# A graph and mixture-of-experts kernel: edges ranked by products on TensorE, and the second ordering's positions taken after the node table

## The chip, the cores and the metric

The program runs on one core of a Trainium2 chip. Its engines are TensorE (PE in the profile), VectorE (DVE), ScalarE (ACT), GpSimd (POOL) and SyncE (SP), each with a queue of its own; they wait for one another on semaphores. The metric is the device time of one execution in microseconds (us).

## The reference, cut to what matters

There are 3125 nodes of 256 features and 50000 edges, given sorted by destination. Two rounds follow one another; each is a graph layer and a feed-forward layer, every one added to x.

```
edge_index = stack([src, dst])
x = x + gnn0(layernorm(x), weight, bias, edge_index, edge_weight)  # segment_sum(messages, dst)
x = x + ffn0(layernorm(x))                     # shared MLP + best two of four experts
x = x + gnn1(layernorm(x), edge_index, ...)    # softmax over the edges of a source, segment_sum(messages, src)
x = x + ffn1(layernorm(x))                     # one expert of 32 for each node
```

The first graph layer sums messages by destination, the second by source. Both need the edges grouped by blocks of 125 nodes (25 blocks), so the kernel works out, for each edge, its place in an order by block of the destination and in another by block of the source.

## The kernel before

**Layout.** The edges lie as 125 partitions by 400 columns (EP, EC). Nodes lie as 25 blocks of 125 rows. An *item* is a group of 256 (first layer) or 128 (second) edges of one block; `item_base`, `item_pair` and `item_first` say, for each item, its block and where in the ordered edge list it starts.

**The prologue.** VectorE does, in this order: copies of keys and payloads (L1189 to L1196); `bucket(0)`, the ordering by destination; `bucket(1)`, the one by source; `norm_stats()` over x and the normed rows (L1269 to L1287); with ScalarE the squares and their sums (L968, L1298), which end in the signal `table0_ready`. At that signal ScalarE issues the write of the node table `table0` (L970).

`bucket(which)` marks the block of every edge: one comparison of the keys with 26 bounds (L1200) and one difference (L1202) give `hot`, 25 blocks of 125 x 400 marks. Then a loop over the 25 blocks: TensorE multiplies the marks of a block with a matrix of ones (L607, the count of a column over all partitions) and with `before` (L608, a triangle of -1, minus the marks in later partitions), each into its own bank of the eight in PSUM; VectorE scans the first over the columns (L1211), carries its end to the next block (L1212), adds the second (L1213), masks the sum with the block's marks (L1216) and adds it to `pos_f` (L1217). The result goes to `pos[which]` (L1219). For the first ordering a flag follows that says whether the edges are already in order by destination (L1221 to L1229, with one product at L883, signal `order_known`). Then the items: counts and their running sums in `blk`, a comparison of all item numbers with 25 running sums on 128 partitions, its sum over the blocks, a product with the steps and again a sum (L1242 to L1246), and from these `item_first`, `item_base` and `item_pair` (signal `items_ready`).

**Behind the table's signal.** VectorE splits the squared norms (L1300 to L1305), prepares the bias (L1309 to L1317), copies the table to a first bf16 part (L1566), waits for the table's write, and then takes remainders and further parts (L1568 to L1571) and clears the sums (L1572). The first edge loop (28 laps) begins at L1324.

**GpSimd** builds constants (L474 to L506), waits for `order_known`, and in `gather0` waits for the table's write; it then gathers rows of the table, 16 gathers a lap into one of three slots `far0` (L537). Behind it comes `scatter(1)`, which writes the payloads of the second ordering to their places (L521), and `gather1`, the gathers of the second graph layer (L560).

**SyncE** loads inputs and weights (L343), waits for `pos_ready` and `order_known`, writes the payloads in the order in which they lie when the edges are already ordered (L450), waits for both item tables, and loads the edges of the items (L406), eight small transfers a slot, behind one register load each.

**TensorE** turns two weights at its start (L589, L594), waits for them on SyncE's loads, and then runs `ranks(0)`, the flag's product and `ranks(1)`.

Of the kernel before, what the change touches and what calls it, by code (L numbers as in the profile page):

```python
# [10 lines left out]
I32 = mybir.dt.int32  # L11


D = 256
NB = 25
BN = 125
# [24 lines left out]
SUM_BANKS = 3  # L41
SC = 8
# [20 lines left out]
START = {"rank_free": 3, "hot_n0_ready": 1, "nd_read": 1, "sum_read0": SUM_BANKS, "hot_n_ready": 1, "ad_copied": 1,  # L63
# [62 lines left out]
def gnn_moe_kernel(nc, x, src, dst, edge_weight, g0_w, g0_b, sW1, sb1, sW2, sb2, sW3, sb3, eW1, eb1, eW2, eb2,  # L126
# [7 lines left out]
    with ctx:  # L134
        def sb(name, shape, dt=F32):
            return ctx.enter_context(nc.sbuf_tensor(name, shape, dt))
# [33 lines left out]
        bounds = sb("bounds", [128, NB + 1])  # L170
# [10 lines left out]
        ends = sb("ends", [128, NB + 1])  # L181
        blk = [sb(f"blk{i}", [128, NB + 1]) for i in range(5)]
        pool_mark = sb("pool_mark", [1, 2])
        marks = sb("marks", [128, 20])
        blk_i = [sb(f"blk_i{i}", [128, NB], I32) for i in range(2)]
# [28 lines left out]
        pos_f, pos_v, incl = cut(EC, EP), cut(EC, EP), cut(EC)  # L214
        item_ge = cut(NIMAX * NB).rearrange("p (i h) -> p i h", h=NB)
        ge = rows[0:EP, :, :].rearrange("p b f -> p (b f)")[:, 0:(NB + 1) * EC // 2].bitcast(BF16)
        ge = ge.rearrange("p (h t) -> p h t", t=EC)
        hot = acc[0:EP, 0:NB * EC // 2].bitcast(BF16)
        hot3 = hot.rearrange("p (h t) -> p h t", t=EC)
# [16 lines left out]
        late = sb("late", [128, 2 * 2500])  # L236
        hot_w = late[:, 0:T0 * BN].rearrange("p (j n) -> p j n", n=BN)
# [49 lines left out]
        def cut_late(*shape):  # L287
# [8 lines left out]
            if len(shape) == 3:  # L296
# [22 lines left out]
                 "dve_step keys_ready hot_ready rank_mm rank_free pos_ready items_ready staged_0 staged_1 "  # L319
# [153 lines left out]
        def _(pool):  # L473
# [9 lines left out]
            pool.iota(bounds[:, :], [[BN, NB + 1]], base=0, channel_multiplier=0, allow_small_or_imprecise_dtypes=True)  # L483
# [22 lines left out]
            pool.tensor_copy(ident_b[:, :], ident[:, :]).then_inc(S["consts"], 1)  # L506

# [18 lines left out]
            def gather0():  # L526
# [15 lines left out]
                for n in range(3):  # L542
                    slot_rows(n, 16 * IPH0)
# [39 lines left out]
        def _(pe):  # L583
# [13 lines left out]

            def ranks(which):

                pe.wait_ge(S["hot_ready"], which + 1)  # L600
                with pe.Fori(0, NB // CH) as i:
                    for c in range(CH):
                        a, b = bank[2 * (c % 4)], bank[2 * (c % 4) + 1]

                        pe.wait_ge(S["rank_free"], i * CH + c + which * NB + (3 if c == 0 else 0))
                        r = hot[:, bass.ds((i * CH + c) * EC, EC)]
                        pe.matmul(a[:, 0:EC], ones_b[:, :], r, start=True, stop=True)  # L607
                        pe.matmul(b[0:EP, 0:EC], before[:, :], r, start=True, stop=True).then_inc(S["rank_mm"], 1)  # L608
# [523 lines left out]
        def _(dve):  # L1132
# [64 lines left out]
            do(dve.memset(ends[:, 0:1], 0.0))  # L1197

            def bucket(which):
                do(tt(ge, key[which].unsqueeze(1).to_broadcast([EP, NB + 1, EC]),  # L1200
                      bounds[0:EP, :].unsqueeze(2).to_broadcast([EP, NB + 1, EC]), ALU.is_ge))
                tt(hot3, ge[:, 0:NB, :], ge[:, 1:NB + 1, :], ALU.subtract).then_inc(S["hot_ready"], 1)  # L1202
                do(dve.memset(pos_f, 0.0))
                with dve.Fori(0, NB // CH) as i:
                    own.enter(i, 4 * CH)
                    for c in range(CH):
                        a, b = bank[2 * (c % 4)], bank[2 * (c % 4) + 1]
                        h = i * CH + c
# [753 lines left out]
```

## Time and profile before

| what | value |
| --- | --- |
| median of 3 runs | 3282.23 us (3281.31 to 3292.15) |
| profiled execution | 3287.54 us, its span 3285.8 us |
| TensorE busy | 2240.5 us, 68% |
| VectorE busy | 1944.1 us, 59% |
| GpSimd busy | 1450.6 us, 44% |
| ScalarE busy | 1229.7 us, 37% |
| mean granted TensorE clock | 0.773 |

The profiled execution is one of its own, 5.3 us above the median of the runs. Its span is the time from the first to the last instruction; 1.7 us lie around it. A busy share is a mean over all stages; which engine sets the time has to be read stage by stage. In rows of a timeline the first number is the start in us from the span's start, the second the length in us; the bracket behind tells how long the engine had been idle and what ended that.

### The profile page before, as it was taken

To read this page: it belongs to the slowest core of one execution; us is meant where nothing else is said; L and a number is where in the kernel's file an instruction comes from. 1 tells how busy PE (TensorE), PEld (TensorE's weight loads), DVE (VectorE), ACT (ScalarE), POOL (GpSimd) and SP (SyncE) were. 2 spreads that over 40 slices of the span, in tenths; PEclk is the share of its full clock that TensorE was granted. 3 is DMA by queue.
4 is the path that set the end of the run, shared out by engine and by line. 5 is a ranking of instruction groups with operands and counts; after the bars stand their busy time and mean duration, and the time that the engine had idled before them with its cause. 6 is when DMAs were issued, how large, how long until landed. Compare 5 with 4: busy or idle time off the path is not lost. (4 is left out here: it accounts for less than half of the span.)

```text
span 3285.8 us, 47942 instructions
## 1 busy us (share of the span) xinstructions
PE 2240.5 (68%) x11103; PEld 1537.5 (47%) x11104; DVE 1944.1 (59%) x6891; ACT 1229.7 (37%) x3341; POOL 1450.6 (44%) x1370
## 2 busy tenths in 40 slices
PE   1010288878862405896468888888888784999996
PEld 0000166556541303563345565666655553666664
DVE  6888466666658595224357777777776667222221
ACT  0000366666631121111146666666665552211220
POOL 1000677777768888777544444444444330000000
PEclk8555589899976756777667778787777766999998
DMA  2000244443471000000122222222223553000001
GB/s 55 10 0 15 79 104 104 101 103 99 104 66 25 2 2 3 3 2 3 39 68 62 61 65 66 65 68 66 59 66 61 53 53 65 1 0 0 0 0 39
DMA packets 147814, 151.07 MB, mean 46 GB/s; under 512 B 97655, under 2 KB 117383, under 8 KB 147716
## 3 DMA queue, kind: packets, MB, share of 16 engines
q0 software_dynamic: 58112, 126.92, 19.0%
q1 hardware_dynamic: 80230, 14.78, 2.4%
q10 hardware_dynamic: 9374, 8.39, 0.9%
q14 instruction: 76, 0.62, 0.1%
q8 instruction: 22, 0.36, 0.0%
HBM read 138.01 MB, written 10.92 MB: 45 GB/s over the span
## 5 line engine op out<-in xcount | busy, mean ns | idle before, releaser
L560 POOL DMA_INDIRECT work<-table_gnn,work x496 | 469.7, 947 | 636.6 <-PE bank L636 443.5
L537 POOL DMA_INDIRECT work<-table_gnn,pay x448 | 441.7, 986 | 513.1 <-DMA table_gnn<-rows 338.9
L521 POOL DMA_INDIRECT edges_by_src<-stage_pay,stage_pos x400 | 528.3, 1321 | 121.8 <-issue 112.4
L636 PE MATMUL bank<-work 128*125 128x260 f32 x992 | 382.3, 538 | 2.4 <-DVE work L1520 1.7
L1527 DVE TENSOR_REDUCE work<-bank 125x4 f32<-125x512 f32 x496 | 326.2, 688 | 91.7 <-PE bank L729 86.0
L671 PE MATMUL bank<-work,late 128*125 128x257 f32 x896 | 268.9, 430 | 50.2 <-DVE rows L1360 30.1
L636 PEld LDWEIGHTS bank<-work 128*125 128x125 f32 x992 | 244.1, 264 | 65.0 <-DVE work L1520 2.1
L729 PE MATMUL bank<-work,sel_head 12*125 12x128 bf16 x1984 | 253.8, 266 | 2.4 <-ACT work L938 1.1
L729 PEld LDWEIGHTS bank<-work,sel_head 12*125 12x125 bf16 x1984 | 184.6, 165 | 149.6 <-issue 123.9
L716 PE MATMUL bank<-pay,ident_b 125*125 125x512 bf16 x496 | 239.8, 504 | 20.9 <-ACT pay L1015 20.4
L1042 ACT ACTIVATE work<-work 128x65 f32<-128x65 f32 x992 | 243.4, 333 | 0.0
L938 ACT ACTIVATE work<-bank 125x512 bf16<-125x512 f32 (+2 forms) x226 | 137.1, 666 | 257.2 <-PE bank L761 197.5
L1352 DVE CUSTOM_DVE_ANT_0 bank<-work,bank 128x256 f32<-128x256 f32 x448 | 191.5, 430 | 69.0 <-DMA work<-table_gnn,pay 57.9
L761 PE MATMUL bank<-ident,work 125*128 125x125 f32 x200 | 32.7, 323 | 285.3 <-issue 121.7
L660 PE MATMUL bank<-acc_all,tmp_all 125*128 x896 | 174.8, 290 | 74.1 <-DVE pay L1352 72.9
L1062 ACT ACTIVATE work<-bank,b_s 128x375 f32<-128x375 f32 (+1 forms) x160 | 83.4, 521 | 358.4 <-PE bank L861 358.4
L671 PEld LDWEIGHTS bank<-work,late 128*125 128x125 f32 x896 | 171.0, 211 | 91.3 <-issue 44.3
L861 PE MATMUL bank<-work,acc_all 128*128 128x375 f32 (+1 forms) x640 | 212.4, 454 | 0.0
L876 PE MATMUL bank<-tmp_all,work 128*125 128x256 f32 x800 | 178.8, 382 | 6.5 <-DVE work L1919 6.5
L1919 DVE TENSOR_TENSOR work<-work,bank 128x375 f32<-128x375 f32 (+1 forms) x160 | 76.9, 481 | 155.7 <-ACT work L1062 153.7
L761 PEld LDWEIGHTS bank<-ident,work 125*128 125x128 f32 x200 | 27.2, 167 | 291.1 <-issue 122.1
L876 PEld LDWEIGHTS bank<-tmp_all,work 128*125 128x125 f32 x800 | 148.1, 188 | 32.7 <-DVE work L1919 7.9
(430 smaller groups left out, 4047.4 us busy)
## 6 DMA issues: line engine op xcount, KB each, us to landing
work<-table_gnn,work POOLq DMA_INDIRECT x496, 2.8
work<-table_gnn,pay POOLq DMA_INDIRECT x448
edges_by_src<-stage_pay,stage_pos POOLq DMA_INDIRECT x400, 2.6
pay<-edges_by_dst SPq DMA_DIRECT2D x224, 4.0 KB
table_gnn<-rows ACTq DMA_DIRECT2D x1, 3222.7 KB
table_gnn<-rows ACTq DMA_DIRECT2D x1, 3137.2 KB
x_rows<-in_x_dram SPq DMA_DIRECT2D x1, 3125.0 KB
out_dram<-x_rows SPq DMA_DIRECT2D x1, 3125.0 KB
```

The lines of the kernel that those rows point to most:

```text
L521: pool.indirect_dma_start(out=buckets[which], out_offset=bass.IndirectOffsetOnAxis(ap=stage_pos[par][:, c:c + 1], axis=0), in_=stage_pay[p ...
L537: pool.indirect_dma_start(out=far0[slot][:, j, 0:S0], out_offset=None, in_=table0, in_offset=bass.IndirectOffsetOnAxis(ap=ebuf0[slot].bitc ...
L560: pool.indirect_dma_start(out=far1[slot][:, j, 0:S1], out_offset=None, in_=table1, in_offset=bass.IndirectOffsetOnAxis(ap=ebuf[slot].bitca ...
L636: mm = pe.matmul(bank[6 + k][0:BN, 0:SA], hot_e[slot][:, j, :], far1[slot][:, j, 0:SA], start=(jj == 0), stop=(jj == SUB - 1))
L671: mm = pe.matmul(bank[5 + (u * IPH0 + k) % SUM_BANKS][0:BN, 0:S0], hot_w[:, j, :], far0[slot][:, j, 0:S0], start=(jj == 0), stop=(jj == SU ...
L716: pe.matmul(bank[TOP_BANKS[j % 4]][0:BN, :].rearrange("p (h e) -> p h e", h=H), ident_b[0:BN, 0:BN], pen[par][:, j * 128:(j + 1) * 128].un ...
L729: mm = pe.matmul(bank[TOP_BANKS[j % 4]][0:BN, h * 128:(h + 1) * 128], sel_head[:, h, :], adT[:, j * 128:(j + 1) * 128], start=False, stop= ...
L861: mm = pe.matmul(t[:, 0:n], W1_s[:, k, m * 128:(m + 1) * 128], xT[:, k, c0:c0 + n], start=(k == 0), stop=(k == 1))
L876: pe.matmul(t[0:BN, 0:D], hid_sel[:, m, b * BN:(b + 1) * BN], W2_s[:, m, :], start=(m == 0), stop=False)
L1042: last = act.activation(part, part, ACT.Copy, scale=ad[3][:, j, h:h + 1])
L1352: dve.tensor_tensor_reduce(out=near, in0=far0[slot][:, j, 0:D], in1=near, scale=1.0, scalar=0.0, op0=ALU.mult, op1=ALU.add, accum_out=gram ...
L1527: dve.tensor_reduce(tile_max[slot][:, j, :], bank[TOP_BANKS[j % 4]][0:BN, :].rearrange("p (h e) -> p h e", h=H), AX.X, ALU.max).then_inc(S ...
```

## The change

Marks: instead of the two wide instructions, VectorE works out the number of the block by a multiplication, a rounding and a correction on 400 columns, and compares it with each of the 25 numbers, one instruction a block (`block_hots`). Both orderings have their own marks, the second in `late`.

Totals: TensorE adds all 25 blocks' counts into one bank (`block_totals`): a product with a shifted matrix `col` puts block h's column counts in row h, and again in row 32 + h. One scan over 57 rows serves all blocks (`block_heads`), in place of 25. The running sums before each block come from a product with a triangle (`block_bases`); sums are split into a low byte and the rest, so that bf16 holds them exactly (`block_carry`).

Ranks: per block, TensorE now adds the product with `before` and one with `row_b` and the carries in the same bank, so that the bank holds the finished place; six banks are used in turn. VectorE copies it into `pos_f` where the block's marks say so (`copy_predicated`, in `positions`).

Items: comparisons on 25 partitions and two f32 products with ones replace the wide ones (`item_tables`, `items`).

Order: VectorE runs marks, heads and carries of both orderings, then the statistics and the table up to `table0_ready`, then `positions(0)`, the flag, both item tables and `positions(1)`, and only then the split of the norms and what follows. GpSimd builds the new constant tables behind the old constants, and waits for the second positions ahead of the third slot's first gathers.

```diff
+RANK_BANKS = 6
+HI = 32
+KH = HI + NB
...
+            def table(ins):
+
+                ins.then_inc(S["tables"], 1)
+                made[0] += 1
+                pool.wait_ge(S["tables"], made[0])
+
+            made = [0]
+            table(pool.memset(col, 0.0))
+            table(pool.memset(tri, 1.0))
+            table(pool.memset(row_sel, 0.0))
+            table(pool.memset(tri[HI:KH, :], 256.0))
+            pool.memset(col[:, NB - 1:NB], 1.0)
+            pool.memset(col[:, HI + NB - 1:HI + NB], 1.0)
+            table(pool.affine_select(out=row_sel, in_=row_sel, compare_op=ALU.not_equal, fill=1.0,
+                                     base=0, pattern=[[-1, NB]], channel_multiplier=1))
+            table(pool.affine_select(out=row_sel, in_=row_sel, compare_op=ALU.not_equal, fill=256.0,
+                                     base=-HI, pattern=[[-1, NB]], channel_multiplier=1))
+            for part in (tri[0:HI, 0:HI], tri[HI:KH, 0:HI]):
+                table(pool.affine_select(out=part, in_=part, compare_op=ALU.is_ge, fill=0.0,
+                                         base=-1, pattern=[[1, HI]], channel_multiplier=-1))
+            table(pool.tensor_copy(row_b, row_sel.unsqueeze(2).to_broadcast([KH, NB, BN])))
+            table(pool.tensor_copy(tri_b[:, 0:HI], tri[:, 0:HI]))
+            table(pool.tensor_copy(tri_b[:, HI:KH], tri[:, 0:NB]))
...
+                    if n == 2:
+                        pool.wait_ge(S["pos_ready"], 2)
...
+            def block_totals(which):
+
+                to = bank[(0, 7)[which]]
+                for h in range(NB):
+                    pe.wait_ge(S["hot_ready"], which * NB + h + 1)
+                    mm = pe.matmul(to[0:KH, 0:EC], col[:, NB - 1 - h:NB - 1 - h + KH], hot[which][:, h, :],
+                                   start=(h == 0), stop=(h == NB - 1))
+                mm.then_inc(S["total_mm"], 1)
+
+            def block_bases(which):
+
+                pe.wait_ge(S["heads_ready"], which + 1)
+                pe.matmul(bank[(0, 7)[which]][0:KH, EC:EC + 2], tri_b[:, 0:KH], heads_b[which], start=True, stop=True)\
+                    .then_inc(S["base_mm"], 1)
+
             def ranks(which):
 
...
+                pe.wait_ge(S["carry_ready"], which + 1)
+                for h in range(NB):
+                    g = which * NB + h
+                    to = bank[1 + g % RANK_BANKS]
+                    pe.wait_ge(S["rank_free"], g + 1)
+                    pe.matmul(to[0:EP, 0:EC], before[:, :], hot[which][:, h, :], start=True, stop=False)
+                    pe.matmul(to[0:EP, 0:EC], row_b[:, h, :], carry[which], start=False, stop=True).then_inc(S["rank_mm"], 1)
+
+            def item_tables(which):
+
+                pe.wait_ge(S["ge_ready"], which + 1)
+                for w in range(2):
+                    mm = pe.matmul(bank[(0, 7)[which]][:, w * NIMAX:w * NIMAX + NIS[which]], ones_row[0:NB, 0:128],
+                                   ge[which][:, w, 0:NIS[which]], start=True, stop=True)
+                mm.then_inc(S["item_mm"], 1)
...
+            pe.wait_ge(S["tables"], 11)
+            for which in range(2):
+                block_totals(which)
+            for which in range(2):
+                block_bases(which)
             ranks(0)
             pe.wait_ge(S["misplaced_ready"], 1)
-            pe.matmul(bank[0][:, 0:1], ones_b[:, :], misplaced_b[:, :], start=True, stop=True).then_inc(S["misplaced_mm"], 1)
+            pe.matmul(bank[0][:, 500:501], ones_b[:, :], misplaced_b[:, :], start=True, stop=True).then_inc(S["misplaced_mm"], 1)
+            item_tables(0)
+            item_tables(1)
             ranks(1)
...
-            do(dve.memset(ends[:, 0:1], 0.0))
-
-            def bucket(which):
...
+
+            def block_hots(which):
+
+                blk = blk_f[which]
+                do(ts(blk, key[which], 1.0 / BN, -0.6, ALU.mult, ALU.add))
+                do(ts(blk_i, blk, 0.0, None, ALU.max))
+                do(dve.tensor_copy(blk, blk_i))
+                do(stt(blk_r, blk, -float(BN), key[which], ALU.mult, ALU.add))
+                do(stt(blk, blk_r, float(BN), blk, ALU.is_ge, ALU.add))
+                for h in range(NB):
+                    ts(hot[which][:, h, :], blk, float(h), None, ALU.is_equal).then_inc(S["hot_ready"], 1)
+
+            def block_heads(which):
+
+                G = GS[which]
+                cum, (total_v, have, _, _, _), (i0, i1, i2) = totals[which], one[which], one_i[which]
+                do(dve.memset(heads_b[which], 0.0))
+                dve.wait_ge(S["total_mm"], which + 1)
+                do(dve.tensor_tensor_scan(cum, bank[(0, 7)[which]][0:KH, 0:EC], ones_row[0:KH, :], 0.0, ALU.add, ALU.mult))
+                ts(total_v, cum[:, EC - 1:EC], 1.0, None, ALU.mult)
+                do(ts(i0, cum[:, EC - 1:EC], 1.0, None, ALU.mult))
+                ts(i1[0:NB, :], i0[0:NB, :], 255, None, ALU.bitwise_and)
+                ts(i1[HI:KH, :], i0[HI:KH, :], 8, None, ALU.arith_shift_right)
+                do(ts(i2, total_v, float(G - 1), None, ALU.add))
+                do(ts(i0, i2, LOG_GS[which], None, ALU.arith_shift_right))
+                do(dve.tensor_copy(have, i0))
+                dve.tensor_copy(heads_b[which][0:NB, 0:1], i1[0:NB, :])
+                dve.tensor_copy(heads_b[which][HI:KH, 0:1], i1[HI:KH, :])
+                dve.tensor_copy(heads_b[which][0:NB, 1:2], have[0:NB, :]).then_inc(S["heads_ready"], 1)
+
+            def block_carry(which):
+
+                NI, G = NIS[which], GS[which]
+                cum, (total_v, have, base, past, spare), ci = totals[which], one[which], carry_i[which]
+                heads = bank[(0, 7)[which]][0:KH, EC:EC + 2]
+                dve.wait_ge(S["base_mm"], which + 1)
+                ts(base, heads[:, 0:1], 1.0, None, ALU.mult)
+                ts(past, heads[:, 1:2], 1.0, None, ALU.mult)
+                do(stt(spare, have, float(G), total_v, ALU.mult, ALU.subtract))
+                do(tt(past, past, have, ALU.add))
+                do(ts(ci, cum, base, None, ALU.add))
+                ts(ci[0:NB, :], ci[0:NB, :], 255, None, ALU.bitwise_and)
+                ts(ci[HI:KH, :], ci[HI:KH, :], 8, None, ALU.arith_shift_right)
+                do(dve.memset(carry[which], 0.0))
+                do(dve.tensor_copy(carry[which][0:NB, :], ci[0:NB, :]))
+                dve.tensor_copy(carry[which][HI:KH, :], ci[HI:KH, :]).then_inc(S["carry_ready"], 1)
+                ts(ge[which][:, 0, 0:NI], item_no[0:NB, 0:NI], past[0:NB, :], None, ALU.is_ge)
+                ts(ge[which][:, 1, 0:NI], item_no[0:NB, 0:NI], past[0:NB, :], spare[0:NB, :], ALU.is_ge, ALU.mult)\
+                    .then_inc(S["ge_ready"], 1)
+                do(dve.memset(pos_f[which], 0.0))
+
+            def positions(which):
+
+                for h in range(NB):
+                    g = which * NB + h
+                    dve.wait_ge(S["rank_mm"], g + 1)
+                    dve.wait_ge(S["rank_free"], g + RANK_BANKS)
+                    dve.copy_predicated(pos_f[which], hot[which][:, h, :].bitcast(I16), bank[1 + g % RANK_BANKS][0:EP, 0:EC])\
+                        .then_inc(S["rank_free"], 1)
+                dve.wait_ge(S["rank_free"], which * NB + NB + RANK_BANKS)
+                dve.tensor_copy(pos[which][:, :], pos_f[which]).then_inc(S["pos_ready"], 1)
+
+            def order():
+
+                do(dve.tensor_copy(next_f[:, :], next_i[:, :]))
+                tt(pos_v[:, 0:EC - 1], key[0][:, 0:EC - 1], key[0][:, 1:EC], ALU.is_gt)
+                do(tt(pos_v[:, EC - 1:EC], key[0][:, EC - 1:EC], next_f[:, :], ALU.is_gt))
+                do(dve.tensor_reduce(misplaced[:, :], pos_v, AX.X, ALU.max))
+                dve.tensor_copy(misplaced_b[:, :], misplaced[:, :]).then_inc(S["misplaced_ready"], 1)
+
+            def order_of_all():
+
+                dve.wait_ge(S["misplaced_mm"], 1)
+                dve.tensor_copy(misplaced_i[:, :], bank[0][:, 500:501]).then_inc(S["order_known"], 1)
+
+            def items(which):
+
                 G, NI = GS[which], NIS[which]
...
+                nos, starts = item_no[:, 0:NI], item_f[:, 0:NI]
+                found = bank[(0, 7)[which]]
+                dve.wait_ge(S["item_mm"], which + 1)
+                do(stt(starts, nos, float(G), found[:, NIMAX:NIMAX + NI], ALU.mult, ALU.subtract))
...
-            bucket(0)
-            bucket(1)
+            for which in range(2):
+                block_hots(which)
+            for which in range(2):
+                block_heads(which)
+            for which in range(2):
+                block_carry(which)
...
+            positions(0)
+            order()
+            items(0)
+            order_of_all()
+            items(1)
+            positions(1)
```

## Rows read from the trace of the kernel before

**Rows 1.** Waits of GpSimd's queue, 340 to 1000 us: releaser, us, times, longest.

```profile
POOL work L537 <- DMA table_gnn<-rows: 338.9, 1, 338.9
...
POOL work L537 <- PE bank L671: 41.0, 20, 11.1
```

**Rows 2.** The same view from 960 to 1700 us.

```profile
POOL work L560 <- DMA table_gnn<-rows: 30.5, 1, 30.5
```

**Rows 3.** Busy time by engine in the second ordering's stretch, granted clock, DMA.

```profile
161.50:265.00 103.50, 18.46 (x50) 7.79 (x50) 89.60 (x128) 0.00 (x0) 0.00 (x0) 0.50 0.00 0
```

**Rows 4.** Timeline of VectorE behind the orderings: start, us, instruction, idle before.

```profile
283.27 8.26 DVE L1269 BATCH_NORM_STATS2 stats<-x_rows  x25 [0.34 <-DVE item_base L1256]
...
317.23 0.18 DVE L1300 COPY sc<-rows 125x25 f32<-125x25 f32 x1
...
349.66 6.85 DVE L1568 TENSOR_TENSOR rows<-rows,acc_all 125x6425 f32<-125x6425 f32 x1 [22.99 <-DMA table_gnn<-rows]
356.55 3.64 DVE L1569 CAST acc_all<-rows 125x6425 bf16<-125x6425 f32 x1
```

**Rows 5.** Timeline of VectorE in the orderings.

```profile
11.65 0.37 DVE L1189 CAST work<-work 125x400 f32<-125x400 int32 x1 [10.41 <-POOL ident_b L506]
11.93 0.36 DVE L1190 CAST work<-work 125x400 f32<-125x400 int32 x1
...
44.48 1.05 DVE L1211 TENSOR_TENSOR_SCAN work<-bank,ends,ones_row 128x400 f32<-128x400 f32 x1 [12.88 <-PE bank L608]
...
45.84 0.57 DVE L1213 TENSOR_TENSOR work<-work,bank 125x400 f32<-125x400 f32 x1
46.57 0.57 DVE L1216 TENSOR_TENSOR work<-work,acc_all 125x400 f32<-125x400 f32 x1 [0.16 <-DVE work L1213]
47.18 0.57 DVE L1217 TENSOR_TENSOR work<-work 125x400 f32<-125x400 f32 x1
...
133.11 0.18 DVE L1234 TENSOR_SCALAR blk_i<-blk 128x25 int32<-128x25 f32 x1
...
159.20 0.28 DVE L1248 TENSOR_SCALAR item_first<-item_f 128x224 int32<-128x224 f32 x1
```

**Rows 6.** Timeline of TensorE in the first ordering.

```profile
43.49 0.51 PE L607 MATMUL bank<-acc_all,ones_b 125*128 x1 [0.66 <-ACT rw_T L938]
...
60.27 0.54 PE L608 MATMUL bank<-acc_all,before 125*125 x1
60.60 0.54 PE L607 MATMUL bank<-acc_all,ones_b 125*128 x1
...
63.91 0.34 PE L607 MATMUL bank<-acc_all,ones_b 125*128 x1 [1.10 <-DVE work L1213]
64.08 0.33 PE L608 MATMUL bank<-acc_all,before 125*125 x1
```

**Rows 7.** Busy time by engine in two short stretches of it.

```profile
60.00:62.00 2.00, 2.00 (x7) 1.12 (x8) 1.29 (x3) 0.00 (x0) 0.00 (x0) 0.50 0.00 0
63.00:65.00 2.00, 0.51 (x2) 0.15 (x2) 1.78 (x4) 0.00 (x0) 0.00 (x0) 0.89 0.00 0
```

**Rows 8.** The page's costliest groups, the f32 products of L671.

```profile
L671 PE MATMUL bank<-work,late 128*125 128x257 f32 x896 | 268.9, 430 | 50.2 <-DVE rows L1360 30.1
```

**Rows 9.** Timeline of GpSimd.

```profile
5.73 1.99 POOL L495 TENSOR_SCALAR_AFFINE_SELECT sel_exp<-sel_exp 32x2048 bf16<-32x2048 bf16 x1
...
350.48 9.57 POOL L537 DMA_INDIRECT work<-table_gnn,pay  x1 [338.87 <-DMA table_gnn<-rows]
360.35 10.26 POOL L537 DMA_INDIRECT work<-table_gnn,pay  x1 [0.30 <-issue]
370.91 0.95 POOL L537 DMA_INDIRECT work<-table_gnn,pay  x1 [0.30 <-issue]
```

**Rows 10.** Waits of SyncE's queue up to 300 us.

```profile
SPq L449 <- DMA edges_by_dst<-pay: 7.4, 1, 7.4
```

**Rows 11.** Timeline of SyncE's queue.

```profile
288.21 170.74 SPq L406 DMA_DIRECT2D pay<-edges_by_dst  x48
```

More of the change, by code:

```diff
@@ L11 @@
 I32 = mybir.dt.int32
+I16 = mybir.dt.int16
 D = 256
@@ L169, in gnn_moe_kernel @@
         ones_row = sb("ones_row", [128, EC])
-        bounds = sb("bounds", [128, NB + 1])
         item_no = sb("item_no", [128, NIMAX])
@@ L180, in gnn_moe_kernel @@
         pos = [sb("pos0", [EP, EC], I32), sb("pos1", [EP, EC], I32)]
-        ends = sb("ends", [128, NB + 1])
-        blk = [sb(f"blk{i}", [128, NB + 1]) for i in range(5)]
         pool_mark = sb("pool_mark", [1, 2])
         marks = sb("marks", [128, 20])
-        blk_i = [sb(f"blk_i{i}", [128, NB], I32) for i in range(2)]
         item_base = [sb(f"item_base{i}", [128, NIS[i]]) for i in range(2)]
@@ L213, in gnn_moe_kernel @@
         key = [cut(EC, EP), cut(EC, EP)]
[L214 to L219, printed above, removed]
+        pos_v = cut(EC, EP)
+        blk_f, blk_r = [cut(EC, EP) for _ in range(2)], cut(EC, EP)
+        blk_i = cut(EC, EP, I32)
+        totals = [cut(EC, KH) for _ in range(2)]
+        carry_i = [cut(EC, KH, I32) for _ in range(2)]
+        one = [[cut(1, KH) for _ in range(5)] for _ in range(2)]
+        one_i = [[cut(1, KH, I32) for _ in range(3)] for _ in range(2)]
+        heads_b = [cut(1, KH, BF16) for _ in range(2)]
+        ge = [cut(2 * NIMAX, NB).rearrange("p (w i) -> p w i", w=2) for _ in range(2)]
+        col = cut(42, EP, BF16)
+        tri = cut(KH + 1, KH)
+        tri_b = cut((KH + 1) // 2, KH, BF16)
+        row_sel = cut(NB, KH)
+        at[0] = max(at[0], 2 * T0 * SP)
+        pos_f = [cut(EC, EP) for _ in range(2)]
+        carry = [cut(EC // 2, KH, BF16) for _ in range(2)]
+        row_b = cut(NB * BN // 2 + 1, KH, BF16)[:, 0:NB * BN].rearrange("p (h m) -> p h m", m=BN)
+        hot = [acc[0:EP, 0:NB * EC // 2].bitcast(BF16).rearrange("p (h t) -> p h t", t=EC)]
         at[0] = 0
@@ L236, in gnn_moe_kernel @@
         late = sb("late", [128, 2 * 2500])
+        hot.append(late[0:EP, 0:NB * EC // 2].bitcast(BF16).rearrange("p (h t) -> p h t", t=EC))
         hot_w = late[:, 0:T0 * BN].rearrange("p (j n) -> p j n", n=BN)
@@ L482, in _ @@
             pool.memset(ones_b[:, :], 1.0)
-            pool.iota(bounds[:, :], [[BN, NB + 1]], base=0, channel_multiplier=0, allow_small_or_imprecise_dtypes=True)
             pool.iota(item_no[:, :], [[1, NIMAX]], base=0, channel_multiplier=0, allow_small_or_imprecise_dtypes=True)
@@ L596, in _ @@
             pe.wait_ge(S["w_turn"], 1)
-            def ranks(which):
[L600 to L608, printed above, removed]
+            def block_totals(which):
[9 more added lines that the diff above has]
+                    .then_inc(S["base_mm"], 1)
+            def ranks(which):
+                pe.wait_ge(S["carry_ready"], which + 1)
[11 more added lines that the diff above has]
+                mm.then_inc(S["item_mm"], 1)
             def turn0(n, slot, half):
@@ L1248, in bucket @@
+            def items(which):
+                G, NI = GS[which], NIS[which]
+                nos, starts = item_no[:, 0:NI], item_f[:, 0:NI]
+                found = bank[(0, 7)[which]]
+                dve.wait_ge(S["item_mm"], which + 1)
+                do(stt(starts, nos, float(G), found[:, NIMAX:NIMAX + NI], ALU.mult, ALU.subtract))
                 do(ts(item_first[which][:, :], starts, float(E), None, ALU.min))
-                do(ts(item_base[which][:, :], item_base[which][:, :], float(NB - 1), None, ALU.min))
+                do(ts(item_base[which][:, :], found[:, 0:NI], float(NB - 1), None, ALU.min))
```

49 lines of the change are left out of this document (2 added, 47 removed).

## The prediction

> **What bounds the kernel now.** The program is one core working through stages, so I asked first which stage can still move the end. The waits on GpSimd's queue [rows 1] answer it: its first gather of node rows for the first graph layer stands 338.9 us behind the write of the node table, and after that start GpSimd is held by others for 41.0 us (by TensorE's sums) in some 600. So the first tenth of the span is a prologue in which the gathers don't run, and the first edge loop is then paced by gathers and sums together. Behind the loop GpSimd's scatter of the second ordering and the dense stage run side by side; the second layer's first gather waits for the second table, not for the scatter [rows 2]. Scatter and dense stage both begin where the first edge loop ends, so no later stage waits for anything that is fixed to the start of the program: a prologue that is shorter by d should make the program shorter by d.
>
> Second, what fills the prologue. In the second ordering's stretch VectorE is busy 89.60 of 103.50 us, TensorE 18.46 and GpSimd 0 [rows 3]. The order of VectorE's queue is the order of the prologue: ordering by destination, its item table, ordering by source, its item table, and only at 283.27 us the statistics of x; the table is ready at 317.23, its write is what the gather waits for, and VectorE itself goes on at 349.66, when the write has landed [rows 4]. The table needs nothing of the two orderings. So the sum is made on VectorE's queue: from its start to the 6.85 us subtraction at 349.66, behind which the order of work is the same in both kernels.
>
> **The change, part by part.** Prices of VectorE instructions, from [rows 5]: 400 columns from one SBUF operand 0.37 us, 0.40 with the wait behind it, 0.28 from start to start when no wait stands between; two operands of 400 columns, 0.61 from start to start; a scan of 400 columns out of PSUM 1.05, 1.09 with the wait; an instruction of some 25 columns 0.21; one of 224 columns 0.31.
>
> *Block marks.* Per ordering the two wide instructions of L1200 and L1202 go; three one-operand and two two-operand instructions come (3 x 0.40 + 2 x 0.61 = 2.4) and 25 comparisons with a constant. These are unseen here; between 0.28 and 0.50 each (one operand fast, or at the rate of two), I take 0.29, the nearest row: 9.7 us an ordering. Both orderings end near 14.7 + 19.4 = 34 us, at worst near 44. This costs nothing as long as TensorE can't start before 43.49, where its first rank product starts, behind weights that SyncE loads and that don't change [rows 6].
>
> *Totals.* 50 products of 400 columns follow on TensorE. [...] All slow would be 16.7 us, all fast 8.5; I take a slow start of some 15 products, 11 us: end at 54.5.
>
> *Heads and carries.* Heads: one scan and ten small instructions, 1.09 + 10 x 0.21 = 3.2; the first ordering's hide behind the second's totals, the second's don't: 57.7. Carries, per ordering: four small, seven of 400 columns (0.40), two of 224: 0.84 + 2.8 + 0.62 = 4.3 (5.8 if the integer forms go at the two-operand price); two of them: 66.3. There the statistics start, instead of at 283.27: **217.0 us earlier**. What has gone are 50 rounds of scan, add, mask and sum, and the wide item comparisons.
>
> *Statistics to table.* 283.27 to 317.23, 34.0 us [rows 4], unchanged: table ready at T = 100.3.
>
> *What now stands between table and subtraction.* Before, 32.4 us passed there (349.66 - 317.23), of which 23.0 were idle behind the write [rows 4]. Now VectorE does there: positions of the first ordering, 25 predicated copies from PSUM. No such copy is in the trace. Its bounds are a one-operand instruction (0.40) and the scan out of PSUM (1.09, the dearest of 400 columns); its shape, one mask and one source, is that of the two-operand instructions, so I take 0.62: 15.5, plus 0.4 for the cast. TensorE needs 2 x 0.33 = 0.67 a block at the low clock, with six blocks in banks beforehand, 19 x 0.67 = 12.7: covered, though it would bind if the copies were cheap. Then the order test (three small, two of two operands) 1.9; TensorE's flag product and two f32 item products, 0.43 each for 257 columns at the mean clock [rows 8], with the way there and back 1.5, for which VectorE waits; the first item list, nine instructions at 0.31, 2.8, the flag 0.2, the second list, seven, 2.2; the second ordering's positions 15.9; and the work that stood there before, 317.23 to 326.67 (349.66 - 22.99), 9.4. Sum 49.8 against 32.4: **17.4 us back**. Of the 32 us of the table's write all is now covered by work, and 17.4 us of work stick out.
>
> *GpSimd and SyncE.* Eleven table builds on GpSimd follow the constants; at 1.99 us for 2048 columns [rows 9] the widest, 3125 columns, is 3.0 and all some 6: 11.6 to 18, long before 43.49. SyncE's payload write now waits for the order flag, near T + 22, beside the table's write, and the first item loads wait for it: 7.4 us for the write [rows 10], 5 of register loads (283.27 to 288.21 [rows 4, 11]), and until a slot of eight loads has landed I guess 7 more, no row having it. The first gather comes near T + 42, not with the table's landing. On its engine only the other gathers queue behind it. It costs little: in the trace the first two gathers took 9.57 and 10.26 us instead of 0.95 and the first ended with VectorE's cast (350.48 + 9.57 = 360.05 against 356.55 + 3.64) [rows 4, 9], so until the casts are over, T + 71 now, a gather that starts early gets nowhere. GpSimd will by then have done three to six instead of two, worth 0 to 5 us, of which I take 1. Slot two also waits for the second positions, T + 42: over in time.
>
> [...]
>
> **Sum.** -217.0 + 17.4 - 1 = -200.6. The profiled execution took 3287.54 us (span 3285.8, 1.7 around it): 3086.9. The runs' median, 3282.23, lies 5.3 lower: 3081.6 for a median. I say **3083**, a little above, since more of the open prices can turn out high than low. A change of 0.3%, 10 us, is about what a measurement of this kernel can tell from none.
>
> **The rivals.**
> *Dear copies.* A predicated copy with a 16-bit mask at the scan's 1.09: 50 x 0.47 = 24 more, 3107. For: it reads PSUM and a mask, and must leave what is not marked. Against: two operands, one of them in PSUM, take 0.57 here, as from SBUF [rows 5]. 14 in 100.
> *Late items.* The payload write shares the 16 DMA engines with the table's write and lands after it, T + 40; loads as above, first gather near T + 52, or T + 72 if both crawl. For: the two are in flight together for the first time. Against: some 32 + 7 us one after the other is the worst that the two durations give. Up to T + 71 the casts hide it; at T + 72 two gathers done and 1.25 each are missing, some 5 us: 3088. 10 in 100.
> *Held builds.* GpSimd's builds are held, as its gathers were, until VectorE pauses after the marks: 34 + 6 = 40, no loss, or with slow marks 44 + 6 = 50, 6.6 later than 43.5: 3090. 8 in 100. [...]
> *Not faster: positions that swallow the gain.* One mechanism: the copies are so slow that 50 of them cost 200 us more, at 0.62 + 4.0 = 4.6 us each; from there on it decides, and at 5 us each the time is 3083 + 50 x 4.4 = 3303. Against: the scan, the dearest here, is 2.6 ns a column, and this is 11.5. 2 in 100.
> *The gain isn't passed on.* The saved 200 us come back where something downstream waits for work that starts elsewhere; only the second scatter runs on its own, and it had ended 30.5 us before the gather that follows it [rows 2]; were it to bind, it too starts with the loop's end. 2 in 100, near no change.
>
> **How the numbers follow.** My forecast, with errors of some 12 us in its terms, holds 64 in 100; the three rivals that are still far below before hold 32, the other two 4. Bounds: all products fast (-2.5), copies at TensorE's fast pace, 0.40 (-11), a lead of the gathers of 5 (-4): 3065. All slow (+5.7), integer forms at the high price (+3), builds (+6.6), dear copies (+24): 3122. For 8 in 10: 3062 to 3120; 3065 and 3122 would need every term at the same end, but the edge loops may shift by a few us of their own. Faster 0.96, same 0.02, slower 0.02.
>
> **What would show it.** Totals starting near 43.5 and ending by 55; the statistics starting near 66; the table's write at 100; 25 copies spaced 0.6 behind it, no idle of 23 us before L1568's counterpart, which starts near 150; the first gather near 143, and two to four long ones among the first; from there every stage the same length. I am wrong if copies are spaced over 1 us, if the statistics start after 75, or if a later stage changes its length by more than 10: then something in the loops, not the prologue, has moved.

## The result and the profile after

The kernel after takes 3184.18 us (median of 4 runs, 3175.3 to 3196.53) against 3282.97 (4 runs) for the kernel before: ratio 0.9696, 95% interval 0.9658 to 0.9734. It is faster by 99 us; 200 were forecast. The profiled execution took 3186.66 us, its span 3184.9.

The prologue gave nearly what was forecast; more than half of it was lost again in the second layer's edge loop. The view by source line, of the second layer's gathers, shows where. Its columns are the shortest, middle and longest duration in ns, then the first and the last start. After:

```profile
L598 POOL DMA_INDIRECT work<-table_gnn,work x496: 940/946/1107, 1434.3 to 2617.3; - x166
```

Before:

```profile
L560 POOL DMA_INDIRECT work<-table_gnn,work x496: 940/946/1117, 1647.0 to 2722.0; - x166
```

The same view of the first layer's gathers, after and before:

```profile
L573 POOL DMA_INDIRECT work<-table_gnn,pay x448: 942/946/10261, 149.9 to 763.0; - x150
L537 POOL DMA_INDIRECT work<-table_gnn,pay x448: 940/946/10260, 350.5 to 965.5; - x150
```

The second loop starts 212.7 us earlier and ends 104.7 earlier: 1183.0 us from the first gather to the last instead of 1075.0, with the same 496 gathers of the same length. The stages in one table (us; the first row ends at the start of the subtraction at 349.66 of [rows 4] and of its counterpart L1675, the others lie between gathers of these views):

| stage | before | after | difference |
| --- | --- | --- | --- |
| start to subtraction | 349.7 | 161.9 | -187.7 |
| to the first layer's last gather | 615.8 | 601.1 | -14.7 |
| to the second layer's first gather | 681.5 | 671.3 | -10.2 |
| to the second layer's last gather | 1075.0 | 1183.0 | +108.0 |
| to the end | 563.8 | 567.6 | +3.8 |

What VectorE waited for in the second edge loop (releaser, us in total, times, longest), after:

```profile
DVE work L1634 <- PE bank L788: 108.0, 209, 2.9
DVE work L1567 <- issue: 75.3, 60, 5.2
DVE work L1439 <- issue: 65.7, 19, 6.2
DVE acc_all L1648 <- PE bank L695: 54.6, 59, 1.7
DVE work L1594 <- DMA work<-table_gnn,work: 54.6, 25, 15.4
```

Before, the counterparts:

```profile
DVE work L1487 <- DMA work<-table_gnn,work: 85.9, 44, 25.3
DVE work L1527 <- PE bank L729: 84.9, 163, 2.9
DVE work L1460 <- issue: 46.3, 60, 0.9
DVE acc_all L1541 <- PE bank L636: 35.4, 59, 1.7
...
DVE work L1332 <- issue: 12.2, 19, 0.7
```

"Issue" is time in which the engine waited for nothing that the profile shows. On the loop's first two lines (L1439 and L1567) it grew by 53.5 and 29.0 us, 82.5 in all. Its longest stretch went from under 1 us to over 5, and the waits for gathers shrank: VectorE itself is late. On L1439 it is so at the head of 18 of the 19 turns, all but the first, the one that no jump back leads to. VectorE's timeline shows one of these, at the head of a turn of three laps:

```profile
1750.84 0.69 DVE L1634 TENSOR_REDUCE work<-bank 125x4 f32<-125x512 f32 x1 [0.54 <-PE bank L788]
1754.70 0.17 DVE L1439 TENSOR_TENSOR work<-item_base,work 128x8 f32<-128x8 f32 x1 [3.17 <-issue]
1757.04 0.17 DVE L1567 TENSOR_SCALAR work<-a_src 125x4 f32 x1 [2.17 <-issue]
```

The two laps between show 0.75 us ahead of L1567 and nothing ahead of L1439. The DMA view has two queues of a kind that the kernel doesn't issue, `instruction` (packets, MB, share). One of them, q8, has 23 packets (22 before), 5 of them in this loop (4 before). The other is q14. From 1741 to 1760 us, around this one turn:

```profile
q14 instruction: 4, 0.03, 0.6%
```

In narrower windows they stand alone, starting at 1744.2, 1751.9, 1754.4 and 1757.0: the last two start 0.3 us or less ahead of the two late instructions. Which packet an instruction waits for isn't shown. In the whole execution, after:

```profile
q14 instruction: 167, 1.37, 0.1%
```

and before:

```profile
q14 instruction: 76, 0.62, 0.1%
```

In the second edge loop alone, from the first gather to the last, after and before:

```profile
q14 instruction: 96, 0.79, 0.2%
q14 instruction: 5, 0.04, 0.0%
```

They are 8.2 KB each: with 19 turns, some 4.8 packets a turn that weren't there. The change touches no line of this loop. What it moved is its place: counted in the two built programs, the loop is 278 instructions of VectorE in both, and starts at instruction 1949 before and 1990 after, because VectorE's prologue has 41 instructions more (its two loops of 68 gave way to straight code). TensorE's code ahead of the loop grew too, by 112.

### The profile page after: what moved, and what is told of

It reads as the page before. It is cut to its first block and busy times, and to the rows that moved or that the text cites. A ratio compares the mean times of both kernels' runs of the same rounds, so it can differ in the third digit from the quotient of the medians.

```text
span 3184.9 us, 47466 instructions
## 1 busy us (share of the span) xinstructions
PE 2302.3 (72%) x11163; PEld 1564.7 (49%) x11164; DVE 1786.8 (56%) x6768; ACT 1231.1 (39%) x3341; POOL 1464.3 (46%) x1382
## 5 line engine op out<-in xcount | busy, mean ns | idle before, releaser
L695 PE MATMUL bank<-work 128*125 128x260 f32 x992 | 394.2, 551 | 2.4 <-DVE work L1627 1.7
L788 PEld LDWEIGHTS bank<-work,sel_head 12*125 12x125 bf16 x1984 | 198.3, 177 | 162.5 <-issue 145.4
L788 PE MATMUL bank<-work,sel_head 12*125 12x128 bf16 x1984 | 270.2, 279 | 2.1 <-ACT work L1004 1.1
L775 PE MATMUL bank<-pay,ident_b 125*125 125x512 bf16 x496 | 252.1, 529 | 21.4 <-ACT pay L1081 21.0
L1081 ACT ACTIVATE pay<-bank 125x512 bf16<-125x512 f32 x124 | 67.3, 594 | 254.4 <-PE bank L685 254.4
```

The source lines that it names most:

```text
L695: mm = pe.matmul(bank[6 + k][0:BN, 0:SA], hot_e[slot][:, j, :], far1[slot][:, j, 0:SA], start=(jj == 0), stop=(jj == SUB - 1))
L775: pe.matmul(bank[TOP_BANKS[j % 4]][0:BN, :].rearrange("p (h e) -> p h e", h=H), ident_b[0:BN, 0:BN], pen[par][:, j * 128:(j + 1) * 128].un ...
L788: mm = pe.matmul(bank[TOP_BANKS[j % 4]][0:BN, h * 128:(h + 1) * 128], sel_head[:, h, :], adT[:, j * 128:(j + 1) * 128], start=False, stop= ...
```

## The experiments

The theory: the loop's time goes with the place of its code on VectorE, and at the new place every turn of it waits for packets of q14. Rivals: TensorE's code, or something in the data, GpSimd or the clock. Do-nothing instructions move code without touching work: waits on a semaphore long reached, two in one instruction. On VectorE they stand where it waits for the first gather of the layer anyway.

**dve_pad64**

```
             local_nodes1(1, 1, 0)
+            for _ in range(128):
+                dve.wait_ge(S["dense_left"], 1)
             dve.wait_ge(S["got_0"], 16 * T)
```

> The kernel after, with 64 do-nothing instructions (waits on a semaphore that has long been reached) put into VectorE's code just before the wait for the first gather of the second edge loop; nothing else moves. Theory A (the place of VectorE's code: the body of its second edge loop, 278 instructions, starts at its instruction 1990 instead of 1949 and at this place every turn of three laps fetches it again, some 5 packets of 8 KB and two stalls of 3.2 and 2.2 us, 19 times): the loop starts at 2054, every turn's fetch goes away, the instruction queue falls from 167 to about 76 packets, the time from 3184 to 3085 (3075 to 3100). Theory B (TensorE's code, 112 instructions later than before, is what is fetched again, and VectorE only waits for it): no change, 3184, 167 packets. Theory C (the loop is longer because of its data, GpSimd or the clock, not because of code): no change, 3184; packets may change without the time.

What Theory A says of the kernel after is measured there, but for one thing: no trace shows what a packet holds, so that the packets bring the loop's own code is the author's reading. 96 packets in 19 turns are 5 a turn. In 18 of the turns VectorE stands idle for 3.2 to 6.2 us ahead of L1439 and for 2.1 to 5.2 ahead of L1567. Of the 36 starts behind these waits 29 come 0.03 to 0.36 us after the start of a packet of q14, the other seven 2.6 to 3.1 after one.

Ratio to before 0.9376 (0.9352 to 0.9401), 77 packets, 6 of them in the second edge loop. On 3282.97 us that is 3078. Its waits of VectorE in the second loop are again those of before:

```profile
DVE work L1567 <- issue: 46.3, 60, 0.9
...
DVE work L1439 <- issue: 12.6, 19, 0.7
```

Its gathers:

```profile
L598 POOL DMA_INDIRECT work<-table_gnn,work x496: 940/946/1166, 1445.7 to 2517.5; - x166
```

64 instructions that do nothing take 105 us off by the two ratios (3.2% of the time before), and 90 to 95 against the medians of dve_pad128 and pe_pad144 below, which were taken beside it.

**dve_pad128** (the same with 256 waits)

> As the run with 64, but with 128 do-nothing instructions, so the loop starts at VectorE's instruction 2118. [...] Theories B and C: 3184, 167 packets.

By the theory this asks after how many instructions the place repeats. After 128: the loss is back. Only after 256: the loop lies elsewhere and is most likely fast, near 3085 with 76 packets.

0.9649 (0.9626 to 0.9672), 168 packets: the loss is back, and with it the answer that the place repeats after 128 instructions. The second loop takes 1181.4 us (1183.0 in the kernel after). Theories B and C have 3184 here too, but dve_pad64 spoke against both: 3078 where they had 3184.

**pe_pad144** (288 such waits ahead of `turn(0, 0)` on TensorE)

> The kernel after, with 144 do-nothing instructions in TensorE's code ahead of its second edge loop instead, so that this loop starts at its instruction 1840, as far into a block of 256 (and of 128) as the 1584 of the kernel before; VectorE's code is left where it is. Theory A: no change, 3184 and 167 packets. Theory B: 3085 and about 76 packets. Theory C: 3184.

0.9666 (0.9638 to 0.9694), 167 packets, the same as after. TensorE's place is not it. The 144 instructions brought one packet more on q8 (24 for 23), of 16.4 KB, and none on q14.

**before_pad41** (the kernel before, with 82 waits at the same spot)

> The kernel before, with 41 do-nothing instructions in VectorE's code ahead of the second edge loop, which puts the loop at instruction 1990, exactly where it lies in the kernel after. Theory A: the kernel before takes the loss too: 3282 + 100 = 3382 (3370 to 3395), the packets rise from 76 to about 167, the second edge loop from 1075 to about 1180 us. Theories B and C: 3282 and 76 packets.

1.0267 (1.0243 to 1.0291), 167 packets, and the second loop, from the first gather to the last, takes 1181.1 us:

```profile
L560 POOL DMA_INDIRECT work<-table_gnn,work x496: 943/949/1193, 1654.7 to 2835.8; - x166
```

The kernel before, with its own orderings, loses 106 us in this loop, and 88 in the whole by the ratio (0.0267 of 3310.62, the median before beside it; the medians differ by 93). The change's content has no part in it.

**dve_pad22** and **dve_pad106** (44 and 212 waits) ask how wide the bad stretch is. A narrow one, that ends less than 22 places from 70, leaves both fast, at 0.938 of the kernel before with 77 packets; Model H is a wide one.

> The kernel after with 22 do-nothing instructions ahead of the second edge loop: the loop starts at VectorE's instruction 2012, place 92 in blocks of 128. Known so far: places 6 and 29 are fast, place 70 is slow (three kernels). [...] Model H (the slow stretch is wide, for example half of all places): 0.967 and 167 packets.

> The same with 106 do-nothing instructions: the loop starts at 2096, place 48 in its block, 22 below the slow place 70. [...] Model H: 0.967 and 167 packets here or at place 92, or at both.

0.9401 (0.9364 to 0.9437) with 77 packets and 0.9369 (0.9323 to 0.9416) with 78: both good. All kernels of this study by the loop's place (its first instruction, the remainder by 128):

| kernel | start | place | second loop, us | packets |
| --- | --- | --- | --- | --- |
| dve_pad64 | 2054 | 6 | 1071.8 | 77 |
| rows125 (below) | 2054 | 6 | 1086.0 | 77 |
| alt_bank (below) | 2054 | 6 | 1085.5 | 77 |
| positions_first (below) | 2055 | 7 | 1091.9 | 77 |
| before | 1949 | 29 | 1075.0 | 76 |
| front87 (below) | 2077 | 29 | 1078.7 | 77 |
| dve_pad106 | 2096 | 48 | 1081.3 | 78 |
| after | 1990 | 70 | 1183.0 | 167 |
| before_pad41 | 1990 | 70 | 1181.1 | 167 |
| pe_pad144 | 1990 | 70 | 1185.0 | 167 |
| dve_pad128 | 2118 | 70 | 1181.4 | 168 |
| dve_pad22 | 2012 | 92 | 1085.5 | 77 |

The bad stretch is narrower than the 44 places between 48 and 92. How wide it is, and why it lies there, is not shown.

**front87** moves both loops, with 87 instructions ahead of the first

```
             local_nodes0(1, 1, 0)
+            for _ in range(174):
+                dve.wait_ge(S["parts_ready"], 1)
             own_norms(0, 0)
```

> The kernel after with 87 do-nothing instructions ahead of the FIRST edge loop instead, none ahead of the second: the first loop starts at VectorE's instruction 571 and the second at 2077, which are, counted in blocks of 128, the places 59 and 29 that both loops have in the kernel before. Theory A (place in blocks of 128): the second loop is as fast as before (1075 us, 5 packets in it), and the first loop gives back the 15 us that the kernel after had over the kernel before in it: 3103 + 15 = 3118, 76 packets. If the 15 us of the first loop come from something else than place (transfers, order of items): 3103. If place doesn't matter but only that something moved: between the two, no rule.

0.9418 (0.9389 to 0.9448), 77 packets. The second loop is good, as its place says. The first takes 615.5 us from the subtraction to its last gather, as before (615.8; 626.1 in before_pad41, at the same place), against 601.1 to 608.1 in the kernel after and the seven others that have it at the same place (100) and start its gathers at about 150 us. So place moves this loop too. VectorE's waits in it agree: front87 and the kernel before have an "issue" wait that the kernel after, dve_pad64 and positions_first don't show (before_pad41 has 9.2 us of it):

```profile
DVE bank L1459 <- issue: 12.5, 8, 1.9
DVE pay L1352 <- issue: 8.9, 7, 1.6
```

That all 14.7 us are place isn't shown: in positions_first, at place 100 but with gathers that start only 10.6 us behind the subtraction, the stage takes 612.9. Packets don't tell here: this loop has 482 instructions, and it fetches 53 packets in the kernel before, the kernel after and front87 alike.

**rows125**, in dve_pad64, goes to the other surprise, the rank products (below)

```
-        carry = [cut(EC // 2, KH, BF16) for _ in range(2)]
+        carry = [cut(EC // 2, EP, BF16) for _ in range(2)]
-        row_b = cut(NB * BN // 2 + 1, KH, BF16)[:, 0:NB * BN]...
+        row_b = cut(NB * BN // 2 + 1, EP, BF16)[:, 0:NB * BN]...
+            table(pool.memset(row_b, 0.0))
-            table(pool.tensor_copy(row_b, ...
+            table(pool.tensor_copy(row_b[0:KH, :, :], ...
...
-            pe.wait_ge(S["tables"], 11)
+            pe.wait_ge(S["tables"], 12)
```

> The kernel with 64 do-nothing instructions ahead of the second edge loop (dve_pad64), and in it the second rank product with as many rows as the first: carries and row selector have 125 partitions instead of 57, the added rows zero (one more memset in GpSimd's table build). Theory D (the weight load of a product waits until the product before it is through, because the two have different row counts, 125 and 57): the rank products come every 0.34 us instead of 0.52, the copies that follow them every 0.69 instead of 1.04, positions of each ordering 17 us instead of 21 and 23, so 8 to 11 us less: 3103 to 3094. Rival E (it is because two products in a row add into one bank): spacing stays 0.52, 3103.

The products start 0.37 and 0.34 us apart, those of the kernel after 0.52 (rows below): as Theory D has it, not Rival E.

**alt_bank**, in dve_pad64 (shortened: the numbering of the banks and the waits and signals are left out)

```
+  for h0 in range(0, NB, 2):
+      for h in pair: pe.matmul(bank of h, before, hot[which][:, h, :], start=True, stop=False)
+      for h in pair: pe.matmul(bank of h, row_b[:, h, :], carry[which], start=False, stop=True)
```

> dve_pad64 with the rank products in another order: of two blocks first the two products of 125 rows into two banks, then the two of 57 rows into the same two banks, so that no two products in a row go into one bank; nothing else changes. Rival E (same bank in a row): every product comes 0.34 us after the last, copies every 0.69, 3103 to 3094. Theory D (different row counts): only every second transition (125 to 125, 57 to 57) has its load hidden, spacing 0.34 and 0.52 by turns, 0.43 in the mean, copies every 0.86, about 4 us less than dve_pad64: 3099. A clock or transfer cause: 0.52 everywhere, 3103.

A pair of products takes 0.855 us, 0.43 a product (rows below): again as Theory D has it.

The weight loads of the kernel after, on TensorE's timeline, one every 0.52 us, each 0.18 long and 0.34 behind the end of the one before it, about a product's time at the granted 0.50 (0.33 in [rows 6]):

```profile
105.00 0.18 PEld L658 LDWEIGHTS bank<-acc_all,before 125*125 125x125 bf16 x1 [0.34 <-DVE work L1320]
105.52 0.18 PEld L659 LDWEIGHTS bank<-work 57*125 57x125 bf16 x1 [0.34 <-issue]
106.04 0.18 PEld L658 LDWEIGHTS bank<-acc_all,before 125*125 125x125 bf16 x1 [0.34 <-issue]
```

The products of rows125:

```profile
101.22 0.58 PE L659 MATMUL bank<-acc_all,before 125*125 125x400 bf16 x1
101.59 0.54 PE L660 MATMUL bank<-work 125*125 125x400 bf16 x1
101.93 0.58 PE L659 MATMUL bank<-acc_all,before 125*125 125x400 bf16 x1
```

0.37 and 0.34 apart, in the same bank, still at a granted 0.50 (101 to 104 us): the load is hidden. L660's runs from 101.26 to 101.49, under the product that started at 101.22. The weight loads of alt_bank, where a row is a pair of loads of the same kind, the second of them under a running product:

```profile
102.25 0.29 PEld L659 LDWEIGHTS bank<-acc_all,before 125*125 125x125 bf16 x2 [0.57 <-DVE work L1324]
103.10 0.29 PEld L662 LDWEIGHTS bank<-work 57*125 57x125 bf16 x2 [0.57 <-issue]
```

A pair every 0.855 us, 0.43 a product, as one exposed and one hidden load give (0.18 + 2 x 0.34 = 0.86). In these runs different row counts (125 and 57) exposed the load, at 0.52 us a product; the shared bank, with equal row counts in rows125, did not. The subtraction starts at 153.4 and 154.7 us instead of 162.8, 9 and 8 us earlier. In the whole it can't be told: 0.9393 (0.9369 to 0.9418) and 0.9403 (0.9368 to 0.9438) against 0.9376. The first gather waits for the payload and the item loads, 149.5 and 149.9 us against 151.0.

**positions_first**, in dve_pad64

```
             positions(0)
+            positions(1)
             order()
             items(0)
             order_of_all()
             items(1)
-            positions(1)
```

(and `ranks(1)` behind `ranks(0)` on TensorE.)

> dve_pad64 with one part of the change undone: the positions of the second ordering stand right after those of the first, ahead of the order flag and the item tables, on VectorE and on TensorE. Theory F (the item tables feed the first gather, and the second ordering's positions, 23 us, are then ahead of them): first gather 23 us later (150 to 173), the rest 15 to 23 us later, 3103 to 3118 to 3126. Rival (the first gather waits for the scattered payload in any case, which does not move): 3103.

0.9427 (0.9394 to 0.946). The first gather starts at 175.9 us instead of 151.0, the last of the layer at 778.2 instead of 764.6. So the positions of the second ordering, put last, are worth 14 us at the end of the first loop; over the whole the medians differ by 0.5% (17 us), with intervals that overlap by little.

## Why the prediction was wrong

**The step that failed** is "from there every stage the same length", in its first form "no later stage waits for anything that is fixed to the start of the program". Its reason, that no transfer or semaphore ties a later stage to the start, is contradicted by no wait row. What it left out: the length of the prologue in instructions sets where the loops behind it lie. The second edge loop went from 1075.0 to 1183.0 us. Of the 108, 82.5 are the two "issue" waits on VectorE. Of the rest, the wait rows above give 11: waits for TensorE's products grew by 23 and 19 us, at a granted clock of 0.71 in the loop instead of 0.75, and waits for gathers fell by 31. Of the other 14, 4 are busy time (763.9 against 760.1 us); the remainder lies in gaps that these rows don't list.

With the loop moved by 64 instructions the time is 3078 on the scale of the forecast, which was 3083. That it is so near is in part luck: in the profile of dve_pad64 the subtraction starts 12.7 us later than the forecast has it (162.8 against 150.1), and the first loop is 14.0 shorter than before (601.8), which no term had.

The prediction's own line "if a later stage changes its length by more than 10: then something in the loops, not the prologue, has moved" came true to the word. So did its sign "copies are spaced over 1 us": about half of the 50 copies are 1.04 apart.

**The prologue, term by term.** VectorE's timeline after:

```profile
65.36 0.75 DVE L1370 BATCH_NORM_STATS2 stats<-x_rows  x2 [0.36 <-DVE work L1312]
...
99.13 9.75 DVE L1320 COPY_PREDICATED work<-acc_all,bank 125x400 f32<-125x400 int16 x14
109.29 0.60 DVE L1320 COPY_PREDICATED work<-acc_all,bank 125x400 f32<-125x400 int16 x1 [0.41 <-PE bank L659]
110.33 0.60 DVE L1320 COPY_PREDICATED work<-acc_all,bank 125x400 f32<-125x400 int16 x1 [0.44 <-PE bank L659]
...
120.36 0.37 DVE L1323 CAST pos<-work 125x400 int32<-125x400 f32 x1
...
129.08 6.24 DVE L1320 COPY_PREDICATED work<-late,bank 125x400 f32<-125x400 int16 x9
...
151.92 0.58 DVE L1323 CAST pos<-work 125x400 int32<-125x400 f32 x1
...
161.92 6.85 DVE L1675 TENSOR_TENSOR rows<-rows,acc_all 125x6425 f32<-125x6425 f32 x1
```

- *Marks hidden, totals 11 us, heads and carries:* right. TensorE's timeline has the totals from 44.43, behind the same weights as [rows 6], to 54.77, 10.3 us (the forecast's 16.7 all slow and 8.5 all fast are 50 times the 0.33 and the 0.17 from start to start in [rows 6], at the granted 0.50 and in the stretch at 0.89 of [rows 7]):

```profile
44.43 6.11 PE L641 MATMUL bank<-acc_all,work 125*57 125x400 bf16 x25 [0.31 <-ACT rw_T L1004]
50.38 4.39 PE L641 MATMUL bank<-late,work 125*57 125x400 bf16 x25
```

- *Statistics at 66.3, table at 100.3:* 65.36 and 99.13.
- *Positions, 25 copies at 0.62, TensorE "covered" at 0.67 a block:* mis-sized, and the overlap fails. A copy takes 0.60 us, 0.70 from start to start while banks are full. But a block costs TensorE 1.04, because the two products' weights have 125 and 57 rows and neither load is hidden (0.52 a product), and the copies, once the banks filled ahead are used up, wait 0.44 each. The two runs of copies took 21.2 and 22.8 us instead of 15.5 each, 13.0 too little. That is all of the miss between table and subtraction: 62.8 us against 49.8.
- *Item tables and order flag, some 9 us:* 8.7 (120.36 to 129.08).
- *First gather near 143, two to four long gathers:* 149.94, and three. What the early start is worth stays open (front87 above speaks for little, positions_first for more than the 1 us put on it); GpSimd's timeline after, with the counterparts of the long gathers in [rows 9]:

```profile
149.94 1.12 POOL L573 DMA_INDIRECT work<-table_gnn,pay  x1 [130.06 <-DMA pay<-edges_by_dst]
...
157.83 3.90 POOL L573 DMA_INDIRECT work<-table_gnn,pay  x1 [0.30 <-issue]
162.04 10.26 POOL L573 DMA_INDIRECT work<-table_gnn,pay  x1 [0.30 <-issue]
172.60 10.26 POOL L573 DMA_INDIRECT work<-table_gnn,pay  x1 [0.30 <-issue]
```

The two gathers of 10.26 us lie beside two-operand subtractions as well as casts (162.04 to 172.30: subtraction to 168.77, cast from 168.80 to 172.44), so the prediction's reading, that casts hold them, is too narrow.

So start to subtraction gave 187.7 us, nearly all of the shortfall by the one term, and the first loop added 14.7, which no step had.

**The rivals.** Dear copies: not so, 0.60 us, though the copies were slow for TensorE's sake. Late items: the gathers came 7 us late, under the casts. Held builds: GpSimd's last table was ready at 19.9 us. The hold seems to have gone the other way: VectorE's first instruction below, of two operands, started while GpSimd built its widest table (15.86 to 18.98) and ended 0.44 us behind it; the second is its twin for the other ordering. It cost nothing, since VectorE later waits 14.82 us for the totals (at 50.65).

```profile
15.86 3.12 POOL L540 CAST work<-work 57x3125 bf16<-57x3125 f32 x1
...
16.38 3.04 DVE L1271 SCALAR_TENSOR_TENSOR work<-work 125x400 f32<-125x400 f32 x1
...
28.20 0.57 DVE L1271 SCALAR_TENSOR_TENSOR work<-work 125x400 f32<-125x400 f32 x1
```

"The gain isn't passed on" came nearest to what happened, for half of the gain, but by a mechanism that it didn't name.

**Open.** From the first layer's last gather to the second's first it is 671 us in four kernels, 668 in positions_first and 678 to 684 in the other seven, without regard to the places looked at here. So the 10.2 us there are not explained, nor the spread of 20 us in the second loop among the good places. That the packets of q14 bring the loop's own code again is argued from place, packets and jumps back; the runs show the place and the cost (1181 to 1185 us against 1072 to 1092).

## What to carry to other kernels

When a change adds or removes instructions ahead of a long loop, look at that loop's length first, and at the packets of the instruction queue within it: "issue" waits at the head of each turn, with such packets beside them, can mean that the code moved, not the work. Before a change is judged by its time, run it once with some dozens of do-nothing instructions ahead of the loop, in a wait that is there anyway. Here products that follow one another with weights of equal row count hid their loads (0.35 us a product against 0.52), so zero rows were cheaper than a short weight (9 us in the prologue, too little to tell in the whole).

## What the runs showed of the hardware

- A loop of 278 instructions, 19 turns, took 1181 to 1185 us at one place of its code and 1072 to 1092 at five others; at the bad place some 5 packets of 8.2 KB a turn came on an instruction queue, and 128 instructions further it was as slow (1181.4).
- A weight of 57 rows after one of 125, or the reverse, wasn't loaded under the running product (0.52 us a product of 400 columns at a granted 0.50); 125 after 125 was (0.35), and so was 57 after 57, by the mean of 0.43.
- A two-operand VectorE instruction of 400 columns took 3.04 us in the one place where it overlapped a GpSimd cast of 3125 columns (3.12 us), and 0.57 where it didn't.
- A predicated copy of 125x400 from PSUM under a 16-bit mask took 0.60 us.
- In rows125 the granted clock rose to 0.99 between 104 and 118 us, where the kernel after stood at 0.50 with the exposed loads (105 to 120 us). This was not followed up.
